# Gated cross-attention with a ternary feed-forward: maxima found two to three batches ahead, the mask as one more row of the score product, and the shift in four row groups

**Profiler page.** The page is one execution under the profiler, slowest core; times in us unless marked ns, Lnnn a source line. Parts: engine busy times, 40 slices in busy tenths (PEclk is TensorE's granted clock), DMA queues, the critical chain, the costliest instruction groups (busy, mean ns, idle before and its releaser), DMA issues.

```text
span 298.5 us, 6978 instructions
## 1 busy us (share of the span) xinstructions
PE 257.1 (86%) x2576; PEld 157.0 (53%) x2576; DVE 197.2 (66%) x485; ACT 156.4 (52%) x230; POOL 91.6 (31%) x94
## 2 busy tenths in 40 slices
PE   4779999999999899999999989998895769888864
PEld 3454555445555455544555545555464546666643
DVE  5606156656656665575655656566886999999983
ACT  7321354554555555556455455454369555867640
POOL 4741001100200110110021011090201887777873
PEclk9996599999999999999999999999999797999999
DMA  5433012013004001200400100200000001111112
GB/s 119 79 114 114 33 71 70 2 54 121 2 33 135 3 25 73 74 0 35 136 0 33 70 0 22 77 12 2 0 2 0 2 0 36 35 35 35 35 35 70
DMA packets 18680, 13.41 MB, mean 45 GB/s; under 512 B 2408, under 2 KB 16488, under 8 KB 18664
## 3 DMA queue, kind: packets, MB, share of 16 engines
q1 hardware_dynamic: 18232, 13.00, 14.5%
q10 hardware_dynamic: 432, 0.20, 0.3%
HBM read 4.93 MB, written 2.10 MB: 24 GB/s over the span
## 4 chain that ended last, share of the span: by engine, by line
PE 56%; DVE 13%; ACT 12%; issue 8%; POOL 7%; SPq 1%; ACTq 1%; DMA 1%; DVEq 1%; POOLq 0%
PE ps_k L603 12%; PE ps_k L609 11%; ACT probs L494 8%; PE ps_o L618 8%; PE ps_q L589 6%; DVE pair_sum L973 4%; POOL rms L422 3%; PE ps_q L593 3%; PE ps_p L576 3%; PE ps_p L581 3%; PE ps_p L573 3%; PE ps_o L625 2%; DVE neg_max L803 2%; POOL h_lo L412 2%; DVE xs L1015 2%
## 5 line engine op out<-in xcount | busy, mean ns | idle before, releaser
L803 DVE TENSOR_REDUCE neg_max<-ps_q 128x8 bf16<-128x960 f32 x64 | 74.1, 1158 | 36.9 <-PE ps_q L593 35.4
L494 ACT ACTIVATE probs<-ps_k,exp_bias_quad 120x1024 f32<-120x1024 f32 x64 | 70.7, 1111 | 13.5 <-PE ps_k L609 13.5
L603 PE MATMUL ps_k<-q_diag,k_all 32*120 32x512 f32 x256 | 39.3, 648 | 9.0 <-ACT probs L494 9.0
L618 PEld LDWEIGHTS ps_o<-probs,v_blocks 120*32 120x32 f32 x1024 | 24.6, 110 | 40.3 <-issue 36.5
L618 PE MATMUL ps_o<-probs,v_blocks 120*32 120x128 f32 x1024 | 42.1, 283 | 1.7 <-DVE att L815 1.2
L512 ACT ACTIVATE att_t<-ps_o 128x256 f32<-128x256 f32 x32 | 12.3, 384 | 56.3 <-PE ps_o L618 56.3
L812 DVE RECIPROCAL inv_den<-ps_o 128x16 f32<-128x16 f32 x33 | 8.5, 257 | 47.4 <-PE ps_o L625 47.4
L412 POOL TENSOR_TENSOR h_lo<-act_h,h_hi 128x512 fp32r<-128x512 f32 x24 | 33.9, 1438 | 16.7 <-DVE h_hi L968 16.7
L609 PE MATMUL ps_k<-ident_b,neg_max 128*120 128x128 bf16 x512 | 37.1, 227 | 0.4 <-DVE neg_max L803 0.4
L609 PEld LDWEIGHTS ps_k<-ident_b,neg_max 128*120 128x120 bf16 x512 | 32.5, 138 | 6.9 <-issue 5.8
L589 PE MATMUL ps_q<-k_diag,q_round 32*128 32x480 f32 x128 | 31.5, 487 | 3.5 <-DVE neg_max L803 1.7
(11 more groups left out here) (137 smaller groups left out, 385.6 us busy)
## 6 DMA issues: line engine op xcount, KB each, us to landing
xs<-in_x SPq DMA_DIRECT2D x8, 256.0 KB, 3.5
q_round<-q_all SPq DMA_DIRECT2D x8, 256.0 KB, 2.3
q_diag<-q_all SPq DMA_DIRECT2D x32, 64.0 KB, 1.9
context_in<-in_ctx SPq DMA_DIRECT2D x8, 240.0 KB, 3.8
k_diag<-k_all SPq DMA_DIRECT2D x32, 60.0 KB, 1.9
out<-xs SPq DMA_DIRECT2D x7, 256.0 KB, 2.3
wu_raw<-in_L_ffn_w_up SPq DMA_DIRECT2D x1, 256.0 KB, 3.2
wd_raw<-in_L_ffn_w_down SPq DMA_DIRECT2D x1, 256.0 KB, 3.3
```

The costliest lines, as they stand in the source:

```text
L494: act.activation(probs[:, 2 * u:2 * u + 2].rearrange("p r n s -> p (r n s)"), ps_k[0:KV, u * 1024:(u + 1) * 1024], ACT.Exp, bias=exp_bias_ ...
L603: pe.matmul(k_bank[r][0:KV], k_all[par][rows, b * KV:(b + 1) * KV], q_diag[par][rows, :, b * S:(b + 1) * S], start=True, stop=False)
L618: mm = pe.matmul(ps_o[32 * j:32 * j + 32, u * S:(u + 1) * S], v_blocks[par][:, b, h, :], probs[:, h // R, h % R, :], start=(a == 0), stop= ...
L803: dve.tensor_reduce(neg_max[:, b % 2, 8 * u:8 * u + 8].rearrange("p (r n) -> p r n", r=2), ps_q[:].rearrange("p (r c) -> p r c", r=2)[:, : ...
```

**Starting point.**

- time, median of 3 runs: 298.67 us (296.04 to 300.54)
- time of the profiled execution: 300.49 us
- span of the profiled execution: 298.5 us
- TensorE busy (matmul): 257.1 us, 86%
- VectorE, ScalarE, GpSimd busy: 197.2, 156.4, 91.6 us
- chain of waits, by engine: PE 56%, DVE 13%, ACT 12%, issue 8%, POOL 7%

**Computes.**

```python
def _L0_xattn_ref(query, key, value, mask, Wq, bq, Wk, bk, Wv, bv):
    Q = (query @ Wq.T + bq).reshape(B, Sq, H, hd).transpose(0, 2, 1, 3)
    K = (key @ Wk.T + bk).reshape(B, Skv, H, hd).transpose(0, 2, 1, 3)
    V = (value @ Wv.T + bv).reshape(B, Skv, H, hd).transpose(0, 2, 1, 3)
    scores = jnp.einsum('bhqd,bhkd->bhqk', Q, K) / jnp.sqrt(hd)
    scores = jnp.where(mask == 0, -jnp.inf, scores)
    out = jnp.einsum('bhqk,bhkd->bhqd', jax.nn.softmax(scores, axis=-1), V)
    return out.transpose(0, 2, 1, 3).reshape(B, Sq, H * hd)
...
x = x + tanh(g_xattn[0]) * _L0_xattn_ref(_layernorm(x), ctx, ctx, mask, ...)
x = x + tanh(g_ffn[0]) * _L0_ffn_ref(_layernorm(x), w_up, w_down)   # ternary up, gelu, ternary down
```

**Patch.** The mask is no longer added by a matmul: Q is stored in every other row of a tile filled with ones, K in every other row of a tile of 64-row halves, and a DMA per half writes the mask into the row that meets a row of ones, so that `by_query` is two matmuls per half of the heads. The maxima are taken two to three batches ahead. Once per batch one matmul turns them, ScalarE copies them to `max_rows`, and `shift` adds them with sixteen matmuls of four rows each, spread over the four row groups. `spread_k` issues eight DMAs per quad in place of four, two more write the mask, and `spread_q` issues six in place of five. `probs` has two buffers, the order of the tasks on TensorE, ScalarE and VectorE is changed, and the twelve warming matmuls before the first scores are gone.

```diff
-        mask_all = sb("mask_all", [128, QUADS, KV], I32)
-        masked = sb("masked", [128, QUADS, KV], BF16)
-        masked_quad = [sb(f"masked_quad{p}", [128, KV], BF16) for p in range(2)]
+        mask_all = sb("mask_all", [QUADS, NB * KV], I32)
+        masked = sb("masked", [QUADS, NB * KV])
+        masked_row = sb("masked_row", [1, QUADS, NB * KV])
...
-        q_round = [sb(f"q_round{p}", [128, NB * S], F32R) for p in range(2)]
+        q_pairs = [sb(f"q_pairs{p}", [128, PAIRS, NB * S], F32R) for p in range(2)]
         q_diag = [sb(f"q_diag{p}", [128, R, NB * S]) for p in range(2)]
-        k_diag = [sb(f"k_diag{p}", [128, R, NB * KV], F32R) for p in range(2)]
+        k_rows = [sb(f"k_rows{p}", [128, PAIRS * R * NB * KV], F32R) for p in range(2)]
+        k_pairs = [k.rearrange("p (u n c) -> p u n c", u=PAIRS, n=R) for k in (k_rows[0][:], k_rows[1][:])]
         v_blocks = [sb(f"v_blocks{p}", [KV, NB, H, VC]) for p in range(2)]
...
+        neg_max = [sb(f"neg_max{p}", [S, R, 32], BF16) for p in range(2)]
+        max_rows = sb("max_rows", [128, S], BF16)
+        row_of = sb("row_of", [128, R, KV], BF16)
+        row_sum = sb("row_sum", [128, R])
+        probs = [sb(f"probs{p}", [KV, R, R, S]) for p in range(2)]
...
-        task_at = {(0, 0): KP, (0, 1): XT, (1, 0): QP, (2, 0): VP, (3, 0): CT}
-        first_bank_of = {CT: k_bank[0], KP: k_bank[1], VP: k_bank[2], XT: ps_p[:], QP: k_bank[3]}
-        first_tasks = (CT, KP, VP, XT, QP)
+        tasks_at = {0: ((QP, 1),), 1: ((VP, 1),), 2: ((CT, 2),), 3: ((XT, 2), (KP, 2))}
+        first_tasks = ((CT, 0, k_bank[0]), (XT, 0, ps_p[:]), (KP, 0, k_bank[1]), (QP, 0, k_bank[3]),
+                       (VP, 0, k_bank[2]), (CT, 1, k_bank[0]), (XT, 1, ps_p[:]))
...
             def spread_k(q, par):
                 sp.wait_ge(k_ok, q + 1)
-                for n in range(R):
-                    sp.dma_start(k_diag[par][n::R, n, :].bitcast(F32), k_all[par][n::R, :]).then_inc(kdiag_ok[par], 16)
+                for u in range(PAIRS):
+                    for n in range(R):
+                        sp.dma_start(k_pairs[par][2 * n::2 * R, u, n, :].bitcast(F32),
+                                     k_all[par][64 * u + n:64 * u + 64:R, :]).then_inc(kdiag_ok[par], 16)
+
+            def spread_mask(q, par):
+                for s in range(2):
+                    sp.dma_start(k_pairs[par][64 * s + 1:64 * s + 2].bitcast(F32).rearrange("p u n c -> p (u n) c"),
+                                 masked_row[:, bass.ds(q, 1), :].to_broadcast([1, PAIRS * R, NB * KV])) \
+                        .then_inc(kdiag_ok[par], 16)
 
             def spread_q(q, par):
                 sp.wait_ge(q_ok, q + 1)
-                sp.dma_start(q_round[par][:].bitcast(F32), q_all[:]).then_inc(qdiag_ok[par], 16)
+                for u in range(PAIRS):
+                    sp.dma_start(q_pairs[par][0::2, u, :].bitcast(F32), q_all[64 * u:64 * u + 64, :]) \
+                        .then_inc(qdiag_ok[par], 16)
                 for n in range(R):
                     sp.dma_start(q_diag[par][n::R, n, :], q_all[n::R, :]).then_inc(qdiag_ok[par], 16)
 
-            sp.wait_ge(pad_ok, 2)
+            sp.wait_ge(pad_ok, 3)
+            sp.wait_ge(masked_ok, 1)
+            sp.dma_start(masked_row[:], masked[:]).then_inc(maskrow_ok, 16)
             spread_k(0, 0)
             spread_q(0, 0)
+            sp.wait_ge(maskrow_ok, 16)
+            spread_mask(0, 0)
+            load_x(2, 0)
+            sp.wait_ge(pad_ok, 6)
+            spread_k(1, 1)
+            spread_mask(1, 1)
             sp.dma_start(wu_raw[:], w_up.rearrange("(c p) d -> p c d", p=128)).then_inc(ld_ffn, 16)
             sp.dma_start(wd_raw[:], w_down).then_inc(ld_ffn, 16)
-            sp.wait_ge(pad_ok, 4)
 
             def step(k, par, ahead):
                 q = 2 * k + par
-                if ahead == 2:
-                    load_x(q + 2, par)
+                if ahead == 3:
+                    load_x(q + 3, 1 - par)
+                if ahead >= 2:
                     sp.wait_ge(ct_ps, q + 1)
                     load_context(q + 2, par)
                 if ahead:
-                    spread_k(q + 1, 1 - par)
                     spread_q(q + 1, 1 - par)
-
-            quads(sp, step)
+                if ahead >= 2:
+                    spread_k(q + 2, par)
+                    spread_mask(q + 2, par)
+
+            quads_deep(sp, step)
...
-            pool.memset(k_diag[0][:].bitcast(F32), 0.0).then_inc(pad_ok, 1)
+            pool.memset(k_rows[0][:].bitcast(F32), 0.0).then_inc(pad_ok, 1)
+            pool.memset(q_pairs[0][:].bitcast(F32), 1.0).then_inc(pad_ok, 1)
...
-            pool.memset(k_diag[1][:].bitcast(F32), 0.0).then_inc(pad_ok, 1)
+            pool.memset(k_rows[1][:].bitcast(F32), 0.0).then_inc(pad_ok, 1)
+            pool.memset(q_pairs[1][:].bitcast(F32), 1.0).then_inc(pad_ok, 1)
...
+            def out_of_bank(t):
+
+                act.wait_ge(o_ps, O0 + t)
+                act.activation(att_t[:].rearrange("p a s -> p (a s)"), ps_o[:, 0:2 * S], ACT.Copy).then_inc(o_ok, 1)
+
+            def maxima_to_rows(t):
+                act.wait_ge(maxt_ps, t + 1)
+                act.activation(max_rows[:], turned_max, ACT.Copy).then_inc(maxrows_ok, 1)
+
+            maxima_to_rows(0)
+
+            def evacuate_late(q, par, ahead, b):
+
+                task, by = tasks_at[b][-1]
+                if by <= ahead:
+                    evacuate(task, q + by, (par + by) % 2, ps_p[:])
 
             def step(k, par, ahead):
                 q = 2 * k + par
@@ -489,30 +528,31 @@
                     t = NB * q + b
                     if b == 0:
                         act.wait_ge(bquad_ok, q + 1)
+                    act.wait_ge(st_ps, t + 1)
                     for u in range(PAIRS):
-                        act.wait_ge(st_ps, PAIRS * t + u + 1)
-                        act.activation(probs[:, 2 * u:2 * u + 2].rearrange("p r n s -> p (r n s)"),
+                        act.activation(probs[b % 2][:, 2 * u:2 * u + 2].rearrange("p r n s -> p (r n s)"),
                                        ps_k[0:KV, u * 1024:(u + 1) * 1024], ACT.Exp,
                                        bias=exp_bias_quad[par][:, b:b + 1], scale=SCALE).then_inc(exp_ok, 1)
-                        task = task_at.get((b, u))
-                        if task == CT:
-                            if ahead == 2:
-                                evacuate(task, q + 2, par, ps_p[:])
-                        elif task and ahead:
-                            evacuate(task, q + 1, 1 - par, ps_p[:])
-                        if ahead == 0 and (b, u) == (3, 0):
-                            for n, (dst, bank) in enumerate(((wu_t[:], ps_p[:]),
-                                                             (wd_t[:].rearrange("p c d -> p (c d)"), down_bank))):
-                                act.wait_ge(ternt_ps, n + 1)
-                                act.activation(dst, bank, ACT.Copy).then_inc(ternt_ok, 1)
+                        if (b, u) == (0, 0) and ahead:
+                            evacuate(XT, q + 1, 1 - par, ps_p[:])
+                    if ahead == 0 and b == 3:
+                        for n, (dst, bank) in enumerate(((wu_t[:], ps_p[:]),
+                                                         (wd_t[:].rearrange("p c d -> p (c d)"), down_bank))):
+                            act.wait_ge(ternt_ps, n + 1)
+                            act.activation(dst, bank, ACT.Copy).then_inc(ternt_ok, 1)
+                    out_of_bank(t)
+                    if b:
+                        evacuate_late(q, par, ahead, b - 1)
+                    elif ahead:
+                        evacuate(KP, q + 1, 1 - par, ps_p[:])
+                    if ahead or b < 3:
+                        maxima_to_rows(t + 1)
                     if ahead == 0 and b == 3:
                         high_part(0)
                         act.activation(gelu_warm[:], tanh_g[:, 0:1], ACT.Gelu)
-                    act.wait_ge(o_ps, t + 1)
-                    act.activation(att_t[:].rearrange("p a s -> p (a s)"), ps_o[:, 0:2 * S], ACT.Copy) \
-                        .then_inc(o_ok, 1)
 
             quads(act, step)
...
             def by_query(b, par, u):
 
-                for r in (2 * u, 2 * u + 1):
-                    rows = slice(32 * r, 32 * r + 32)
-                    pe.matmul(ps_q[:, (r % 2) * 512:(r % 2) * 512 + R * KV], q_round[par][rows, b * S:(b + 1) * S],
-                              k_diag[par][rows, :, b * KV:(b + 1) * KV], start=True, stop=False)
-                for r in (2 * u, 2 * u + 1):
-                    rows = slice(32 * r, 32 * r + NB)
-                    mm = pe.matmul(ps_q[:, (r % 2) * 512:(r % 2) * 512 + R * KV],
-                                   ident_b[rows, 32 * r + b:32 * r + b + 1].to_broadcast([NB, S]),
-                                   masked_quad[par][rows, :].rearrange("p (o k) -> p o k", o=1).to_broadcast([NB, R, KV]),
```

(234 more changed lines are left out.)

15 lines of the change are left out of this document (2 added, 13 removed).

**Outcome.**

| | before | after |
|---|---|---|
| time, median | 299.35 us (4 runs, 296.04 to 300.54) | 329.27 us (4 runs, 324.34 to 331.13) |
| span of the profiled execution | 298.5 us | 327.3 us |
| first exponential begins | 25.2 us | 34.0 us |
| last exponential begins | 223.9 us | 245.3 us |
| TensorE busy (matmul) | 257.1 us, 86% | 249.4 us, 76% |

The account below looks back on a forecast made before the run. TensorE was taken to bound the attention stage. From 298.7 us, 18 us came off over seven and a half quads (24.97 to 22.6 us each) and 2 in the last, 4.5 went on at the start: about 283 us, range 268 to 297.

Parts of the forecast that it names:

- what the change takes off TensorE: Attention quad: mask matmuls 1.8 us and shift 2.1 us less, exponential waits about 1.5 less, about 1.0 put back: 20.6 us.
- the new shift: TensorE's shift as sixteen four-row matmuls in four row groups: estimated 0.5 us against 1.03 us, 2.1 us a quad less.
- I take 2 us: By-query of the next quad waits for Q's copies: up to 3 us, taken as 2 us, so 22.6 us a quad.
- the sentence on the other side: Strongest case against: small matmuls no faster, full 3 us wait for Q, lower clock; about 305 us; slower by over 2%: 0.15.
- gets a lower clock more often: TensorE, idle in the wait for Q and at the start, drops its clock; part of the 305 us case, no own size.
- the start: Ahead of the first exponential: loses about 4.5 us to larger memsets, more issues and two maxima.
- Larger memsets: At the start: one of three reasons given for the loss of about 4.5 us, without a size of its own.
- the gain: Attention quads: 24.97 to 20.6 us before the wait for Q; the last quad, without transfers, gains 2 us more.

**Why the prediction was wrong.**

It gave 283 us, between 268 and 297; the kernel took 329.27 us, and slower where faster was forecast.

**The main cause.** The maxima are taken so far ahead that the copies of the next quad's Q are needed at the end of the second batch, on a DMA queue that had become the chain: eight copies of K, two mask rows, two loads and six copies of Q, one after another. TensorE waited 31.5 us for them, in seven waits, and over the 7.7 us behind each of them its granted clock was 0.50 to 0.56. With the same copies issued in a better order, and the product waiting only for those that it reads, the kernel took 280.27 us, against 296.41 of before on that chip; with a kernel that leaves the copies out of the loop it was 277.41 us. The rearranged computation is a gain of some 16 to 19 us; the waits and their clock make it a loss of 30.

**Right: what the change takes off TensorE.** The quad was forecast to fall from 24.97 to 20.6 us if nothing waited, with 0.5 us for the new shift. Without copies in the loop it took 19.90 us, with a shift of 0.44 us.

**Right in mechanism, mis-sized: "I take 2 us" for the wait.** The wait for Q at the end of the second batch was foreseen, up to 3 us of it, and 2 us were put in the sum. It was 4.5 us on average (31.5 / 7). Counted from the first batch's exponentials, which end at 124.87 us in the fourth of these quads, TensorE arrived after 10.0 us where 9.8 were forecast, but the copies of Q began after 9.2 us, not 8, and landed after 14.3 us, not 12.8: a mask row took 0.7 us to issue, the two loads of x and context, which the forecast doesn't name on this queue, over 1.4 us with their preparation, and the six copies of Q 3.7 us. Nothing in the profile bore out taking less than the wait that its numbers gave.

**The step that failed: the clock was left out of the sum.** It stood only in the sentence on the other side ("gets a lower clock more often"), as one of three conditions. It was the largest error in the sum, 19 us. In the changed kernel the granted clock was 0.50 to 0.56 over the 7.7 us behind each wait, that is, mostly at the lower level, 1.2 GHz. With sixteen matmuls of the identity put into the same waits it stayed at 1.00, the work from the wait to K's projection took 9.4 us where it had taken 11.9 to 12.8, the quad fell from 27.06 to 24.48 us and the time from 329.27 to 309.34 us, on another chip. The Trainium skill, "TensorE: Matmul & The Clock Gate", section "HAM oscillation — how this bites in real kernels", describes a loop in which each tile's wait for a DMA lets the clock fall, so that every tile starts cold; by that description the trace agrees: over the 7.7 us behind each of the seven waits, of 2.9 to 7.0 us, the clock was 0.50 to 0.56. The profile before already showed the lower level: TensorE's mean clock was 0.66 between 20 and 40 us, in the first batches.

**Too small: the start.** 4.5 us were forecast; the first exponential came 8.8 us later (34.0 against 25.2 us). "Larger memsets" was the wrong reason for the first scores: GpSimd had ended those at 5.7 us and then waited 4.15 us for VectorE, which converts the mask ahead of the first statistics and waited for its load until 7.98 us. The first scores then came 6.1 us late, released by the mask rows, which are copied last. (The second set of larger memsets, from 18.0 to 23.9 us, does show: two VectorE instructions beside it took 6.0 us, where four took 1.1 us before. But TensorE had what they make 2.9 us before the mask rows let it go on.) The other 2.7 us hold the second maximum and the turning ahead of the first exponential, and the clock: the change also leaves out the twelve warming matmuls, and the granted clock was 0.50 from 27.5 to 34.0 us, where it was 1.00 from 20 to 24 us before. No run put them back, so their share is open.

**Missed: the hand-over to the feed-forward layer.** From the start of the last exponential to the first product of the feed-forward layer it took 2.4 us before and 7.6 us after, since the turning and division of the batch before and all products of the last batch now lie between. With the copies in the better order and the product waiting only for its own it was still 6.7 us.

By the profiled executions the 28.8 us are: start 8.8, from the first exponential to the last 12.6 (198.7 to 211.3 us), hand-over 5.2, feed-forward layer 2.3 (72.1 to 74.4 us). The 12.6 are a gain of 38.5 (160.2 us without copies) and a loss of 51.1 us, of which 31.5 are the waits and 19.0 came back when TensorE was kept busy in them. Laid beside the forecast of 283 us, the waits are 16.5 us more (31.5 where 7.5 quads of 2 us stood), the clock 19.0, the start 4.3, the hand-over 5.2, the feed-forward layer 2.3, and the gain 3.7 us more (38.5 where 34.8 stood: 4.37 us in each of 7.5 quads, and 2 in the last): together about 327 us, the measured span.

**What to carry to other kernels.**

When work is moved ahead, list what its inputs need and when, and give the queue that brings them the same sum that the engine gets: count of issues times the measured time of one, plus the landing, from the moment the source is ready. If it comes out later than the engine arrives, the whole of that difference is in the sum, once per iteration, and with it what the engine's lower clock behind the wait costs, which here was six tenths as much again (19 beside 31.5 us). A wait should count only the copies that the next instruction reads, and whatever doesn't depend on the late source belongs ahead of it on the queue or behind the urgent copies; those two edits turned 329 us into 280.

**What the runs showed of the hardware.**

- Issuing was the limit, not moving: the sync queue took 0.59 us for a copy of 30 KB and the same for one of 64 KB, and the 16 DMA engines of the changed kernel were busy for only 0.24 of the time over 120 to 140 us, and 0.48 from 129.8 to 139.3. The Trainium skill, "Perfetto Trace Analysis", section "What “DMA-bound” means", counts an issuing sequencer whose track is solid with DMA slices as a bound of its own, apart from the DMA engines; by that the trace agrees, from 126.07 to 137.8 us.
- The by-query copies of 128 KB took 3.39 us from issue to landing right behind two loads, the by-key copies of 64 KB that follow them 1.97 us; by the page's medians 3.3 and 2.3 us, and 2.4 us for the by-query copies once the loads and the mask no longer went ahead of them.
- Sixteen matmuls of four rows in the four row groups took 0.44 us, where sixteen with all 128 rows took 1.10 us, at the same granted clock of 1.00.
- The lower clock behind a wait hides in a busy engine: after a wait of 4.15 us TensorE was busy for all of the next 7.70 us, at a mean clock of 0.50, and reached K's projection after 12.46 us; kept busy through the wait it reached it after 9.36 us.
- Matmuls whose result nobody uses paid when they filled a wait that was there anyway: sixteen per quad, 3.84 us of TensorE's time, took the kernel from 329.27 to 309.34 us (on another chip).
- Two VectorE instructions that ran beside GpSimd's memsets (18.0 to 23.9 us of the changed kernel) took 6.0 us, where four of the same took 1.1 us without a memset beside them.
